# Placing edges by (destination block, source block) with pair counts from TensorE, in a graph network kernel

## The edit

An edge's position is now by destination block, then source block, then order among the edges of that pair. For each 16 columns VectorE writes one-hots of both block numbers, TensorE multiplies them (four columns at a time, 32 keys each), and ScalarE keeps the counts of each pair. One scan over 25 x 100 counts on 128 partitions gives the start of each pair for each group of four columns. Then come 25 batches of 16 columns: TensorE spreads each column's keys across lanes and looks the starts up, VectorE compares (16 comparisons of 125 x 125 with a running sum) and works out the rows. GpSimd waits for each batch in turn. TensorE's and ScalarE's work on edge features is laid between the batches, two batches ahead. The number of tiles and the passes stay as they are.

```diff
-FIRST = 80
-LOWER = 13
+BATCH = 16
+BATCHES = COLS // BATCH
+KEYS = 32
...
+        ohd = pool2[0:LANES, 0:COLS * KEYS // 2].bitcast(BF16).rearrange("p (c k) -> p c k", k=KEYS)
+        ohs = big[0:LANES, 0:COLS * KEYS // 2].bitcast(BF16).rearrange("p (c k) -> p c k", k=KEYS)
+        RUN = COLS // 4
+        HS0 = COLS * KEYS // 2
+        upto = pool2[:, HS0:HS0 + NB * RUN].rearrange("p (s g) -> p s g", g=RUN)
+        resets = big[:, HS0:HS0 + NB * RUN].rearrange("p (s g) -> p s g", g=RUN)
...
             pool.wait_ge(s_recinit, 16)
-            pool.wait_ge(s_placed, 1)
             for g in range(COLS // G):
-                if g == FIRST // G:
-                    pool.wait_ge(s_placed, 2)
+                if g % 2 == 0:
+                    pool.wait_ge(s_placed, g // 2 + 1)
...
+            def pair_counts(c):
+
+                act.wait_ge(s_both, c + 1)
+                of = bank[4 + c % 4][:, :].rearrange("p (g k) -> p g k", k=P)
+                for j in range(4):
+                    lo, hi = KEYS * j, KEYS * (j + 1)
+                    nc.scalar.activation(upto[lo:hi, :, 4 * c:4 * c + 4].rearrange("p s g -> p g s"), of[lo:hi, :, lo:lo + NB],
+                                         ACT.Copy).then_inc(s_upto, 1)
+
+            def turned_keys(b):
+
+                if b >= 2:
+                    act.wait_ge(s_look, b - 1)
+                act.wait_ge(s_ohT, b + 1)
+                nc.scalar.activation(ohdF[b % 2], bank[4][:, 0:4 * LANES], ACT.Copy).then_inc(s_ohTc, 1)
+
+            for c in range(BATCHES):
+                pair_counts(c)
+                if c == 6:
+                    edge_features(0)
+                elif c == 14:
+                    edge_features(1)
+            turned_keys(0)
+            for b in range(BATCHES):
+                if b + 1 < BATCHES:
+                    turned_keys(b + 1)
+                if b + 2 < BATCHES:
+                    edge_features(b + 2)
             edge_scores(COLS // G - 1, 1)
 
...
+            def pair_counts(c):
+
+                pe.wait_ge(s_keys, 2 * (c + 1))
+                if c >= 4:
+                    pe.wait_ge(s_upto, 4 * (c - 3))
+                for q in range(4):
+                    t = BATCH * c + 4 * q
+                    last = nc.tensor.matmul(bank[4 + c % 4][:, q * P:(q + 1) * P], ohd[:, t:t + 4, :].rearrange("p c k -> p (c k)"),
+                                            ohs[:, t:t + 4, :].rearrange("p c k -> p (c k)"), start=True, stop=True)
+                last.then_inc(s_both, 1)
+
             def prefixes():
 
-                pe.wait_ge(s_tot, LOWER + 1)
-                nc.tensor.matmul(bank[6][:, 0:NB], tri[0:LANES, :], tot[:, :], start=True, stop=True)
-                nc.tensor.matmul(bank[6][:, 32:32 + NB], ones[0:LANES, :], tot[:, :], start=True, stop=True).then_inc(s_pre, 1)
+                pe.wait_ge(s_tot, 2)
+                nc.tensor.matmul(bank[7][:, 0:NB], same_key, tot[:, :], start=True, stop=True)
+                nc.tensor.matmul(bank[7][:, 32:32 + NB], same_before, tot[:, :], start=True, stop=True).then_inc(s_pre, 1)
+                pe.wait_ge(s_base, 1)
+                nc.tensor.matmul(bank[7][:, 64:65], key_before, of_block[:, 1:2], start=True, stop=True).then_inc(s_pre, 1)
+                pe.wait_ge(s_base, 2)
+                nc.tensor.matmul(bank[7][:, 96:96 + NB], ones[:, :], within[:, :], start=True, stop=True).then_inc(s_pre, 1)
+
+            def turned_keys(b):
+
+                if b:
+                    pe.wait_ge(s_ohTc, b)
+                else:
+                    pe.wait_ge(s_tot, 1)
+                    pe.wait_ge(s_upto, 4 * BATCHES)
+                for q in range(4):
+                    t = BATCH * b + 4 * q
+                    last = nc.tensor.matmul(bank[4][:, q * LANES:(q + 1) * LANES], ohd[:, t:t + 4, :].rearrange("p c k -> p (c k)"),
+                                            identb[0:LANES, 0:LANES], start=True, stop=True)
+                last.then_inc(s_ohT, 1)
+
+            def keys_across(n):
+
+                if n >= 2:
+                    pe.wait_ge(s_later, 4 * (n - 1))
+                for j in range(4):
+                    last = nc.tensor.matmul(bank[5 + 2 * (n % 2)][0:LANES, j * LANES:(j + 1) * LANES],
+                                            e_key[:, 4 * n + j:4 * n + j + 1].to_broadcast([LANES, LANES]), ident[0:LANES, 0:LANES], start=True, stop=True)
+                last.then_inc(s_pairs, 1)
+
+            def places(b):
+
+                for q in range(4):
+                    keys_across(4 * b + q)
+                pe.wait_ge(s_ohTc, b + 1)
+                pe.wait_ge(s_base, 5 + b)
+                if b:
+                    pe.wait_ge(s_picked, b)
+                for q in range(4):
+                    last = nc.tensor.matmul(bank[6][0:LANES, P * q:P * (q + 1)].rearrange("p (j s) -> p j s", s=KEYS)[:, :, 0:NB],
+                                            ohdF[b % 2][:, q * LANES:(q + 1) * LANES], counted[b % 2][:, q], start=True, stop=True)
+                last.then_inc(s_look, 1)
 
 
...
-            for i, buf, loads in edge_loads(pe):
-                pe.wait_ge(s_ea[buf], 16 * loads)
-                edge_transposes(2 * i, 0, buf)
-                if there(2 * i - 1):
+            def edge_features(i):
+
+                pe.wait_ge(s_ea[i % 2], 16 * (i // 2 + 1))
+                edge_transposes(2 * i, 0, i % 2)
+                if i:
                     edge_products(2 * i - 1, 1)
-                edge_transposes(2 * i + 1, 1, buf)
+                edge_transposes(2 * i + 1, 1, i % 2)
                 edge_products(2 * i, 0)
+
+            for c in range(BATCHES):
+                pair_counts(c)
+                if c == 6:
+                    edge_features(0)
+                elif c == 14:
+                    edge_features(1)
+            turned_keys(0)
+            prefixes()
+            pe.wait_ge(s_base, 3)
+            for b in range(BATCHES):
+                places(b)
+                if b + 1 < BATCHES:
+                    turned_keys(b + 1)
+                if b + 2 < BATCHES:
+                    edge_features(b + 2)
             edge_products(COLS // G - 1, 1)
 
...
             dve.wait_ge(s_load_e, 48)
             link(v.tensor_single_scalar(e_int[:, :], e_dst[:, :], 7, ALU.arith_shift_right))
             link(v.tensor_copy(e_blk[:, :], e_int[:, :]))
-            dve.sem_inc(s_blk, 1)
-            scratch = [e_rank[:, :], e_pos[:, :]]
...
-            link(v.tensor_scalar(tot[:, LOWER:NB], tot[:, LOWER:NB], 0.5, None, ALU.mult))
+            link(v.tensor_single_scalar(e_int[:, :], e_src[:, :], 7, ALU.arith_shift_right))
+            link(v.tensor_copy(e_sblk[:, :], e_int[:, :]))
+            for c in range(BATCHES):
+                for of, to in ((e_blk, ohd), (e_sblk, ohs)):
+                    v.tensor_tensor(to[:, BATCH * c:BATCH * (c + 1), :], iota[0:LANES, 0:KEYS].unsqueeze(1).to_broadcast([LANES, BATCH, KEYS]),
+                                    of[:, BATCH * c:BATCH * (c + 1)].unsqueeze(2).to_broadcast([LANES, BATCH, KEYS]), ALU.is_equal).then_inc(s_keys, 1)
+
+            link(v.tensor_copy(identb, ident[:, :]))
             dve.sem_inc(s_tot, 1)
-
+            link(v.tensor_single_scalar(key_i, key_i, KEYS - 1, ALU.bitwise_and))
+            link(v.tensor_single_scalar(same_key, key_i, 0, ALU.is_equal))
+            link(v.tensor_tensor(same_before, same_key, tri[:, :], ALU.mult))
+            link(v.tensor_scalar(key_before.rearrange("p (j k) -> p j k", k=KEYS), iota[:, 0:KEYS].unsqueeze(1).to_broadcast([P, 4, KEYS]),
+                                 lane[:, 0:1], None, ALU.is_gt))
+            for j in range(4):
+                link(v.tensor_reduce(quarter[:, j:j + 1], ident[:, KEYS * j:KEYS * (j + 1)], AX, ALU.add))
+            link(v.scalar_tensor_tensor(e_key, e_blk[:, :], float(KEYS), e_sblk[:, :], ALU.mult, ALU.add))
+            link(v.tensor_scalar(spare[:, :], lane[:, :], float(COLS), float(P * TILES - LANES * COLS), ALU.mult, ALU.add))
+            link(v.tensor_scalar(row_all[:, :], iota[:, 0:COLS], spare[:, 0:1], None, ALU.add))
+            link(v.memset(tcount[:, 3, :], 0.0))
+
+            dve.wait_ge(s_upto, 4 * BATCHES)
+            link(v.tensor_reduce(tot[:, :], upto, AX, ALU.add))
+            dve.sem_inc(s_tot, 1)
             dve.wait_ge(s_recbase, 1)
+            link(v.tensor_copy(rec[:, :, R_SRC], e_src[:, :]))
+            dve.wait_ge(s_pre, 1)
+            link(v.tensor_reduce(of_block[:, 0:1], bank[7][:, 0:NB], AX, ALU.add))
+            link(v.tensor_scalar(of_block_i[:, :], of_block[:, 0:1], float(P - 1), None, ALU.add))
+            link(v.tensor_single_scalar(of_block_i[:, :], of_block_i[:, :], 7, ALU.arith_shift_right))
+            link(v.tensor_copy(of_block[:, 1:2], of_block_i[:, :]))
+            dve.sem_inc(s_base, 1)
+            link(v.tensor_scalar(within[:, :], ident[:, 0:NB], of_block[:, 0:1], None, ALU.mult))
+            dve.sem_inc(s_base, 1)
```

(145 more changed lines are left out.)

## The computation

```python
def reference(x, src, dst, edge_attr_64, edge_weight, ...):
    edge_index = jnp.stack([src, dst])
    h = jnp.maximum(_layernorm(x, axis=-1), 0.0)
    x = x + _L0_gnn_ref(h, edge_index, edge_weight, ...)   # 2 x: segment_sum(w * rsqrt(d[col]) * rsqrt(d[row]) * h[row], col)
    h = jnp.maximum(_layernorm(x, axis=-1), 0.0)
    x = x + _L1_gnn_ref(h, edge_index, edge_attr_64, ...)  # attention, 4 heads, with edge features
    h = jnp.maximum(_layernorm(x, axis=-1), 0.0)
    x = x + _L2_gnn_ref(h, ..., src, dst)                  # attention, 8 heads
    h = jnp.maximum(_layernorm(x, axis=-1), 0.0)
    x = x + _L3_gnn_ref(h, edge_index, ...)                # 2 x: segment_sum(gate * deg norm * h[row], col)
    return x
```

## Baseline

| | before |
|---|---|
| median of 3 runs | 4049.57 us (4049.13 to 4057.45) |
| span of the profiled execution | 4047.2 us |
| GpSimd busy | 2778.2 us, 69% of the span |
| TensorE busy (matmul) | 1884.1 us, 47% |
| VectorE busy | 1829.1 us, 45% |
| ScalarE busy | 1087.5 us, 27% |
| chain that ended last | GpSimd 65%, issue 24%, VectorE 5%, TensorE 3% |

### One profiled run, no edit

The page is one execution under the profiler, slowest core; times in us unless marked ns, Lnnn a source line. Parts: engine busy times, 40 slices in busy tenths (PEclk is TensorE's granted clock), DMA queues, the critical chain, the costliest instruction groups (busy, mean ns, idle before and its releaser), DMA issues.

```text
span 4047.2 us, 44545 instructions
## 1 busy us (share of the span) xinstructions
PE 1884.1 (47%) x10481; PEld 1684.6 (42%) x10482; DVE 1829.1 (45%) x4363; ACT 1087.5 (27%) x3123; POOL 2778.2 (69%) x2907
## 2 busy tenths in 40 slices
PE   7631016666543333455766455555533333433332
PEld 7621015555443333355665445445433333333332
DVE  8890037777643221435555757777721110311111
ACT  3110003222300000167777367777400000000000
POOL 5777777777567777277777177777167777477775
PEclk9995556666666556656566677777756655665565
DMA  4100012122321221233333344444222222322223
GB/s 129 51 8 15 3 39 53 53 53 52 40 58 52 53 53 53 42 87 81 79 80 72 51 134 130 130 130 122 27 58 53 53 53 53 49 53 53 53 53 55
DMA packets 147214, 254.22 MB, mean 63 GB/s; under 512 B 58965, under 2 KB 82932, under 8 KB 146857
## 3 DMA queue, kind: packets, MB, share of 16 engines
q0 software_dynamic: 99328, 193.52, 20.9%
q1 hardware_dynamic: 43354, 47.14, 4.0%
q10 hardware_dynamic: 4430, 12.43, 0.9%
HBM read 236.59 MB, written 16.30 MB: 62 GB/s over the span
## 4 chain that ended last, share of the span: by engine, by line
POOL 65%; issue 24%; DVE 5%; PE 3%; DMA 2%; ACT 1%; DVEq 0%; POOLq 0%; ACTq 0%; SPq 0%
POOL pool L603 28%; POOL arena L603 18%; POOL ACC L603 10%; POOL rec_dram L580 9%; DVE ACC L1915 1%; DMA HN<-in_edge_attr_dram 1%; PE psum L935 1%; PE psum L1049 1%; PE psum L1039 0%; DMA tab_dram<-arena 0%; DVE M L1466 0%; DMA pool<-tab_dram,tblk 0%; DMA arena<-tab_dram,tblk 0%; DVE pool L1903 0%; PE psum L951 0%
## 5 line engine op out<-in xcount | busy, mean ns | idle before, releaser
L603 POOL DMA_INDIRECT arena<-tab_dram,tblk x832 | 795.4, 956 | 401.8 <-issue 249.3
L603 POOL DMA_INDIRECT pool<-tab_dram,tblk x816 | 774.5, 949 | 421.2 <-issue 247.8
L1162 PE MATMUL psum<-pool 128*128 128x128 f32 x1344 | 313.7, 428 | 555.4 <-DMA pool<-tab_dram,tblk 550.3
L1162 PEld LDWEIGHTS psum<-pool 128*128 128x128 f32 x1344 | 291.1, 329 | 579.3 <-issue 579.3
L603 POOL DMA_INDIRECT ACC<-tab_dram,tblk x432 | 407.7, 944 | 131.7 <-issue 131.7
L580 POOL DMA_INDIRECT rec_dram<-arena,ACC x400 | 390.3, 976 | 154.1 <-issue 121.4
L603 POOL DMA_INDIRECT pool<-tab_dram,arena x416 | 401.1, 964 | 131.4 <-issue 126.5
L1139 PE MATMUL psum<-pool 128*128 128x128 f32 x832 | 193.2, 427 | 449.2 <-DMA pool<-tab_dram,arena 368.8
L1217 PE MATMUL psum<-pool 128*128 128x136 f32 (+1 forms) x1664 | 359.7, 397 | 77.8 <-DVE pool L1839 71.7
L1217 PEld LDWEIGHTS psum<-pool 128*128 128x128 f32 x1664 | 333.5, 289 | 89.9 <-issue 51.1
L1139 PEld LDWEIGHTS psum<-pool 128*128 128x128 f32 x832 | 180.2, 329 | 453.6 <-issue 275.6
(11 more groups left out here) (305 smaller groups left out, 3984.5 us busy)
## 6 DMA issues: line engine op xcount, KB each, us to landing
pool<-dst_dram SPq DMA_DIRECT2D x104, 256.0 KB, 3.5
arena<-tab_dram,tblk POOLq DMA_INDIRECT x832, 2.7
pool<-tab_dram,tblk POOLq DMA_INDIRECT x816, 2.5
HN<-in_edge_attr_dram ACTq DMA_DIRECT2D x23, 500.0 KB
ACC<-tab_dram,tblk POOLq DMA_INDIRECT x432, 2.5
pool<-tab_dram,arena POOLq DMA_INDIRECT x416
rec_dram<-arena,ACC POOLq DMA_INDIRECT x400, 2.1
tab_dram<-arena SPq DMA_DIRECT2D x24, 256.0 KB
```

The costliest lines, as they stand in the source:

```text
L603: nc.gpsimd.indirect_dma_start(to[:, j, :], None, tab_dram[k], bass.IndirectOffsetOnAxis(ap=idx[:, G * g + j:G * g + j + 1], axis=0)).then ...
L1162: last = nc.tensor.matmul(psum[:, bass.ds(vals[j] * P, P)], row if k in FLIPPED else one, one if k in FLIPPED else row, start=False, stop= ...
```

## A guess before measuring

GpSimd bound the kernel before; now 24 batches of 15 us after 75 us end placing at 435, 215 us more put the table at 650, moving gathers and later passes about 100 us: 4150 us, 4105 to 4190.

## Timing with the edit

Slower: a run takes 1.1% more time than it did.

The changed kernel takes 4094.76 us (median of 4 runs, 4094.14 to 4096.49) against 4049.35 us (4 runs, 4048.33 to 4057.45): 45 us more, ratio 1.0106 with a 95% interval of 1.0092 to 1.0121.

What follows compares the result with a forecast made beforehand.

Steps and rivals of the forecast that it cites:

- GpSimd's queue of scatters and gathers: Whole kernel: 400 scatters at about 1.28 us each bind it to the first gather, then gathers carry most of the chain.
- tiles with neighbouring sources: Gathers: strongest opposing case, 2,496 gathers over 5% cheaper, ending near 4030 us; not expected, faster given chance 0.04.
- The direction, slower: Whole kernel: the changed kernel takes longer, 4150 us predicted, with chance 0.93 for slower.
- a late table: Before the first gather: table made at 650 us, so first gather at about 656 us instead of 559.
- the late scatters: GpSimd's scatters before the first gather: 33 us later, ending at 587 us, and no longer mattering.
- TensorE's pace in the batches: Placing: TensorE sets each batch at 14 to 15 us, 16 with handshakes, from records of 0.21 us each.
- the prediction's own sum: Start to table: first batch ends about 75 us, 24 batches of 15 us reach 435, 215 us more give 650.
- the predicted batch: Placing: one of 25 batches, taken as 15 us in the sum, against 20.5 us for GpSimd's 16 scatters.
- The smaller step: the start: Ahead of the first scatter: one-hots of pairs, counts, scan and first batch end at about 75 us; scatters 33 us later.

## Review

### Why the prediction was wrong

**The main cause of the outcome.** The kernel is slower by 45 us because GpSimd's first scatter starts 42.2 us later (84.5 in place of 42.3 us). From there scatters and then gathers follow each other at 1.26 to 1.29 us each on average, and nothing behind takes the delay back; 3.5 us more come from slightly slower scatters. Shown: with a first scatter made 49.6 us late by a single wait, the kernel before had its first gather 44.5 us late and took 4094.15 us; with the way to the first scatter of the changed kernel 5.5 us shorter, its first gather came 4.9 us sooner. The delayed old kernel also shows that 5 us of such a delay come back, as later scatters meet less of its early work. So the split between the late start (an estimated 38 to 42 us) and the scatters slowed beside the batches (the rest of 45.7 us) is open by a few us. From the first gather to the end it is 3487 to 3489 us in five of six traced kernels, whatever the order of the records and the length of the placing; in the sixth, with the broadcasts of keys made twice, it is 3499 us.

**What held.** The prediction took GpSimd's queue of scatters and gathers as what sets the end, and saw no gain from tiles with neighbouring sources. The large groups of gathers take 944 to 956 ns each before and after, so this held. The direction, slower, came out right too, but by another path than the one that it was derived from: it was to come from a late table, and came from the late scatters, which the prediction set aside.

**The step that failed: TensorE's pace in the batches.** The prediction priced a batch at 15 us, with 64 to 68 records of TensorE at the 0.21 us that a record took in the kernel before. From that it put the end of placing at 435 us, the table at 650 us and the first gather at 656 us. A batch took 7.98 us, 0.117 us for each of 68 records; placing ended at 275 us, the table was made at 488.4 us, 110 us ahead of the last scatter, and the first gather waited only for the scatters and the records read back. The count of records was right and the price of one was not. The records priced in the kernel before were edge transposes and products; the batches do these on the same shapes in a little over half the time, and the broadcasts of keys had been given the same price. TensorE was at the lower of its two levels, 1.2 GHz, there, and at the upper one, 2.4 GHz, in the batches. The profile of before gives a granted clock of 1.00 for that stretch, and the prediction scaled from it without a word on the clock. The same group of eight records of edge products tells the two apart. First TensorE's timeline in the kernel before, at a granted clock of 1.00:

```profile
99.03 1.69 PE L1049 MATMUL psum<-ue,HN 128*125 128x8 f32 x8
```

Then the changed kernel, first a little after its start and then within a batch, again both at a granted clock of 1.00:

```profile
26.09 1.84 PE L1130 MATMUL psum<-ue,HN 128*125 128x8 f32 x8 [2.12 <-ACT HN L702]
...
105.33 0.94 PE L1130 MATMUL psum<-ue,HN 128*125 128x8 f32 x8
```

The broadcasts of keys show where the pace turns, in the same timeline of the changed kernel:

```profile
65.42 3.72 PE L1092 MATMUL psum<-ident,ACC 125*125 125x125 f32 x16 [1.87 <-DVEq L1458]
...
76.35 3.70 PE L1092 MATMUL psum<-ident,ACC 125*125 125x125 f32 x16 [7.21 <-DVE pool L1489]
...
83.45 1.99 PE L1092 MATMUL psum<-ident,ACC 125*125 125x125 f32 x16
```

The granted clock is given as follows over these stretches:

```profile
65.00:69.20 4.20, 3.72 (x16) 3.44 (x16) 3.95 (x5) 0.00 (x0) 0.00 (x0) 1.00 0.00 0
...
76.30:79.60 3.30, 3.25 (x15) 3.25 (x16) 2.23 (x16) 0.00 (x0) 0.00 (x0) 0.50 0.00 0
...
83.40:86.00 2.60, 2.22 (x19) 2.03 (x19) 2.42 (x13) 0.51 (x2) 1.18 (x2) 1.00 0.24 71
```

Sixteen records take 3.72 us under a "1.00", 3.70 us under 0.50 and 1.99 us under a later 1.00. So the first 1.00 isn't a level that the records bear out. The Trainium skill says in "TensorE: Matmul & The Clock Gate", Part 1, that "the default state is throttled, and activity releases the throttle", and warns there that the recorded clock events can be unreliable. The trace of the changed kernel agrees: TensorE begins at the lower pace and rises behind 16 records at 79.6 us. The kernel before agrees with the first half only: TensorE kept the lower pace through edge features that held it busy 9.6 to 9.9 of every 10 us from 104 to 154 us.

The edge records of the kernel before all lie between 21 and 156 us, at the lower pace. Yet its trace had a hint that they could go faster, in the float32 transposes, four of an edge feature's and later four of the nodes' (128 by 128, so a little larger), both at a granted clock of 1.00:

```profile
100.58 1.07 PE L1039 MATMUL psum<-ident,HN 125*128 125x125 f32 x4
...
288.68 0.60 PE L919 MATMUL psum<-ident,HN 128*128 128x128 f32 x4
```

By this ratio 15 us a batch become 8.4, and the prediction's own sum then has the table at about 490 us (an estimate), ahead of its 587 us for the last scatter.

**What the predicted batch would have done.** The mechanism of that step is real, and only the size was off. With TensorE's broadcasts of keys in each batch made three times, a batch took 14.1 us. Then placing ended at 421.8 us, the table was made 213 us later (the prediction had 215), GpSimd waited 43 us behind its last scatter for the table and what follows it, and the kernel took 4130.9 us (one run). With them made twice, at 10.6 us a batch, placing ended 64 us later than in the changed kernel and the first gather started only 4.8 us later.

**The smaller step: the start.** The prediction had the first batch at about 75 us and so the scatters 33 us later, ending at 587 us, and called them of no matter. They set the time. The first scatter came at 84.5 us: ScalarE's 100 copies of counts, 0.36 us apart, with about 6 us of edge features between them, held the counts until 57.5 us. The prediction named the one-hots, counts, scan and first batch and gave one figure for all, with no term for these copies. With those features taken out the counts were complete 5.9 us earlier. Had the sum gone by the scatters, this term would have given 4049.6 + 33, about 4083 us; with its true size, 42.2 us, and the scatters' 3.5 us it gives 4095 us.

### What to carry to other kernels

Where one engine's queue is the spine of a kernel, look first at when its first entry can start: other engines' later work has slack, and the start has none. Before scaling a TensorE duration to a new place, check its pace against the same operation in another stretch, above all in the first stretch of a trace, and work the sum out at both paces; here the first gather waits for the table at the one and for the scatters at the other. Splitting a block of work into batches helps the consumer only if the part ahead of the first batch gets shorter, and here global counts, sums and a scan had to be complete before the first one.

### What the runs showed of the hardware

A granted clock of 1.00 in the first stretch of a trace need not be a clock that was granted. In the kernel before and in the one with only the late scatter, the same program of degree counts runs on TensorE at 174 to 184 us, at 1.00 in one trace and 0.50 in the other (TensorE's busy time, then granted clock, of the kernel before first):

```profile
174.00:184.00 10.00, 2.88 (x60) 1.00 0.03 3
```

```profile
174.00:184.00 10.00, 2.76 (x56) 0.50 0.03 3
```

A record of it takes 183 ns in the one and 182 ns in the other (medians, 165 to 200 us), with 104 ns for its weight load in both. In the kernel before, the records of edge features never went faster than at the lower pace. In the changed kernel the pace rose at about 79.6 us, behind 16 records of 125 columns back to back. What made it rise there and not in the old kernel was not tried.

Scatters are slower beside other work: 1025 ns each on average from 100 to 250 us in the changed kernel (half of them at most 958 ns, some up to 1375), beside batches and loads of edge features, and 0.95 to 0.96 us where the other engines rest. TensorE's busy share alone doesn't do it: from 100 to 200 us a scatter took 1025 ns with TensorE busy 95 and VectorE 93 us, and with the broadcasts made three times 978 ns with TensorE busy all 100 and VectorE 54 us. Which of the other neighbours does it was not separated.
